# Last attention, second pass: the mask is added in PSUM by VectorE in place of TensorE

## The edit

`attend` gets an argument, `late`: a mask in f32, [128 keys, 256 queries]. Where it is given, `scores_by_key` has no mask matmuls, VectorE adds `late` to each pair of banks in PSUM (128x1024, two per batch), and the exponentials wait for that addition. On VectorE the additions of batch b + 1 stand ahead of the reciprocal of batch b. Only the last attention is given it; the first pass keeps its mask matmuls.

```diff
-def attend(k, a, q, scale, wo, dst, mask=(), row=None, load=None, keys=None, after=None):
+def attend(k, a, q, scale, wo, dst, mask=(), row=None, load=None, keys=None, after=None, late=None):
...
+    masked = k.sig("st_masked")
...
             def scores_by_key(b, x):
                 if b:
                     wait(pe, expd, 2 * b + x - 1)
-                for m, (by_key, ident) in enumerate(mask):
+                for m, (by_key, ident) in enumerate(mask if late is None else ()):
                     for n in range(2):
                         pe.matmul(k.ps[:, 2 * x + n, :].rearrange("p (i n) -> p i n", i=2), ident[:, 0:P],
...
-                                        a.rows(a.queries, g)[:, b * S:(b + 1) * S], start=not mask, stop=True,
+                                        a.rows(a.queries, g)[:, b * S:(b + 1) * S], start=not mask or late is not None, stop=True,
...
+            def add_mask(b):
+                for x in range(2):
+                    st = k.ps[:, 2 * x:2 * x + 2, :].rearrange("p n (i s) -> p (n i) s", i=2)
+                    wait(dve, made, 2 * b + x + 1)
+                    dve.tensor_tensor(st, st, late[:, None, :].to_broadcast([P, 4, S]), ALU.add).then_inc(masked.handle, 1)
+
+            if late is not None:
+                add_mask(0)
             for b in range(B + 1):
+                if late is not None and b + 1 < B:
+                    add_mask(b + 1)
                 if b < B:
                     wait(dve, summed, b + 1)
                     dve.reciprocal(a.inv[:, b % 2, :], k.ps[:, 5, 0:S]).then_inc(inverted.handle, 1)
...
             def exps(b, x):
-                wait(act, made, 2 * b + x + 1)
+                wait(act, made if late is None else masked, 2 * b + x + 1)
...
-        attend(k, a, Queries(k, a, c["a3wq"], None), D ** -0.5, c["a3wo"], k.x, mask3, keys=keys,
+        attend(k, a, Queries(k, a, c["a3wq"], None), D ** -0.5, c["a3wo"], k.x, mask3, keys=keys, late=k.maskT3,
                after=TurnAfter(k, k.x, LN, xs, LN_LN))
```

More of the change, by code:

```diff
@@ L929, in attend @@
                            "recipd", "o_done", "wo_made", "wo_added", "row_based"))
+    masked = k.sig("st_masked")
     counts = {scored: TILES, topped: TILES, turned: TILES, tkept: TILES, made: 2 * B, expd: 2 * B, summed: B, weighed: B,
-              inverted: B, normed: B, out_made: B, added: B, based: 1 if row is not None else 0}
+              inverted: B, normed: B, out_made: B, added: B, based: 1 if row is not None else 0,
+              masked: 2 * B if late is not None else 0}
     base = {s: s.done for s in counts}
```

## What the kernel has to compute

```python
scores = jnp.einsum('bqha,bkha->bqkh', q, k)
scores = scores + mask[None, :, :, None]
attn = jax.nn.softmax(scores * scale, axis=2)
out = jnp.einsum('bqkh,bkha->bqha', attn, v).reshape(b, q_len, d)
return out @ Wout.T
```

## The kernel as it stood

| what | value |
|---|---|
| time, median of 3 runs | 581.47 us (581.32 to 583.78) |
| the profiled execution: its time, its span | 583.46 us, 581.4 us |
| TensorE busy over the span | 473.9 us (82%) |
| VectorE busy over the span | 336.1 us (58%) |
| ScalarE busy over the span | 201.2 us (35%) |
| last attention's second pass | 472.7 to about 501 us |
| granted clock of TensorE, 472.5 to 501 us | 1.00 |
| busy in 484.0 to 489.0 us | TensorE 5.00, VectorE 1.24, ScalarE 2.05 us |
| VectorE in a later batch of the pass | reciprocal 1.76, product 0.42, addition to x 0.41, statistics 0.49 and 0.30 us |
| the variances of a group of tiles, three operations | 0.2 us |
| TensorE in a batch of the pass | mask 1.0 and scores 1.1 us, both twice, sums and values 1.9, projection 0.4 us |

### Profiler output for the unedited kernel

How to read it: one execution, slowest core, us unless ns; L and a number is a source line. 1 busy time by engine, 2 the same in 40 slices (tenths; PEclk the granted TensorE clock), 3 DMA queues, 4 the chain that set the end, 5 groups by cost and what they waited for, 6 DMA issues and landing times. The chain is left out here.

```text
span 581.4 us, 8790 instructions
## 1 busy us (share of the span) xinstructions
PE 473.9 (82%) x3185; PEld 331.9 (57%) x3189; DVE 336.1 (58%) x916; ACT 201.2 (35%) x450; POOL 99.9 (17%) x91
## 2 busy tenths in 40 slices
PE   6898879989996869995659989977997999715970
PEld 5454635466785469995426556564665455514960
DVE  4646759957886324442875566574667633742431
ACT  2362000064640214542316466402223463421540
POOL 6100110032451620002430020030001000250005
PEclk7999879989999769998797989998999999955995
DMA  4796000030000110002182000000000000001012
GB/s 142 309 427 290 1 1 1 0 110 0 1 1 1 37 36 2 1 3 81 28 335 111 1 2 1 1 2 1 0 1 1 2 0 2 1 32 42 1 38 72
DMA packets 7786, 30.78 MB, mean 53 GB/s; under 512 B 896, under 2 KB 5120, under 8 KB 6848
## 3 DMA queue, kind: packets, MB, share of 16 engines
q1 hardware_dynamic: 6720, 28.12, 12.5%
q0 software_dynamic: 1024, 2.10, 1.3%
HBM read 27.59 MB, written 2.62 MB: 52 GB/s over the span
## 5 line engine op out<-in xcount | busy, mean ns | idle before, releaser
L133 PE MATMUL ps<-idle 128*128 128x256 bf16 x301 | 49.2, 309 | 6.2 <-DVE x L561 5.1
L1049 DVE RECIPROCAL work<-ps 128x256 f32<-128x256 f32 x16 | 28.1, 1755 | 43.4 <-PE ps L992 43.4
L1042 DVE TENSOR_REDUCE tops<-ps 128x16 f32<-128x1024 f32 (+1 forms) x32 | 38.9, 1223 | 15.5 <-PE ps L956 15.0
L874 POOL TENSOR_TENSOR small<-small,consts 128x4 f32<-128x4 f32 (+2 forms) x15 | 14.8, 989 | 173.5 <-DVE small L846 132.7
L1847 PE MATMUL ps<-work,wmoe 128*128 128x128 f32 x320 | 42.3, 275 | 0.0
L133 PEld LDWEIGHTS ps<-idle 128*128 128x128 bf16 x301 | 33.6, 115 | 14.3 <-DVE x L561 7.5
L1094 ACT ACTIVATE work<-ps 128x1024 f32<-128x1024 f32 x32 | 32.1, 1022 | 27.5 <-PE ps L978 27.3
L1847 PEld LDWEIGHTS ps<-work,wmoe 128*128 128x128 f32 x320 | 38.9, 192 | 0.0
L1549 DVE SCALAR_TENSOR_TENSOR x<-ps,work,x 128x128 f32<-128x128 f32 x128 | 33.8, 342 | 6.7 <-PE ps L1525 6.5
L1722 POOL DMA_INDIRECT small<-sorted_out,small x16 | 15.2, 952 | 113.2 <-SPq L484 65.2
L1949 DVE TENSOR_TENSOR work<-ps,work 128x256 f32<-128x256 f32 x39 | 16.5, 424 | 28.5 <-PE ps L1858 23.4
(11 more groups left out here) (305 smaller groups left out, 977.9 us busy)
## 6 DMA issues: line engine op xcount, KB each, us to landing
wmoe<-moe_in SPq DMA_DIRECT2D x1, 10752.0 KB, 36.9
wmoe<-moe_in SPq DMA_DIRECT2D x1, 4128.0 KB, 17.4
l1a<-l1a_in SPq DMA_DIRECT2D x1, 2113.5 KB, 11.4
wmoe<-l2f_in SPq DMA_DIRECT2D x1, 1945.0 KB, 7.5
wmoe<-moe_in SPq DMA_DIRECT2D x1, 1536.0 KB, 6.7
wmoe<-l0f_in SPq DMA_DIRECT2D x1, 1232.0 KB, 5.2
work<-sorted_in SPq DMA_DIRECT2D x2, 512.0 KB, 4.0
sorted_out<-work SPq DMA_DIRECT2D x4, 256.0 KB, 2.6
```

The costliest lines, as they stand in the source:

```text
L133: pe.matmul(k.ps[:, bank, col:col + 256], k.idle[:, 0:P], k.idle[:, 0:256], start=True, stop=True)
L1042: dve.tensor_reduce(tops[:, t, :, 0:a.per], k.ps[:, 2 * (t % 2):2 * (t % 2) + 2, :].rearrange("p n (g m s) -> p (n g) m s", g=2, m=a.per), ...
L1049: dve.reciprocal(a.inv[:, b % 2, :], k.ps[:, 5, 0:S]).then_inc(inverted.handle, 1)
```

## A guess before measuring

VectorE was to bound the second pass: additions 6.2, reciprocals 5.3, products 1.3, additions to x 0.8, statistics 1.6, variances 0.2, 15.4 us from 479.65. The last reciprocal comes 3.1 us earlier, giving 578.4 us, range 576.9 to 580.8.

## On the chip

Run time went down by 0.54%.

The changed kernel takes 579.23 us (median of 14 runs, 577.34 to 580.76) against 582.02 us of the kernel before (14 runs, 580.89 to 583.98). The ratio is 0.9946, 95% interval 0.9930 to 0.9962: 3.1 us less, with an interval of 2.2 to 4.1 (the ratio's distance from 1 times 582.02). The profiled execution took 580.43 us; its span is 578.3 us.

What follows compares the result with a forecast made beforehand.

Steps and rivals of the forecast that it cites:

- The bound moves from TensorE to VectorE: Last attention's second pass: 8.3 us of mask matmuls leave TensorE, eight additions join VectorE, which then sets the time.
- An addition of 128x1024 takes 1.24 us: VectorE's mask addition on PSUM, each between scores and exponential: estimated 1.24 us from 415 ns and 691 ns.
- The start is ScalarE's: Start of the second pass: ScalarE's table load, exponential and tops fix the second exponential at 477.50, so it can't move.
- From 479.65 us on the old trace's time: Second pass: VectorE works without a break from about 479.65 to the last reciprocal near 495.05, 15.4 us in all.
- The forecast pass of 22.25 us: Second pass: the last reciprocal was to start near 495.05 in place of 498.19.
- The clock may fall in TensorE's new gaps: Second pass: half clock makes two batches 8.8 us each on TensorE, end near 583.8 us; slower by over 0.5%: 0.08.
- The gap ahead of the last sums: End of the second pass: TensorE was to wait about 3 us before the last sums.
- Every later stage moves along: After the second pass: every later stage moves with the 3.1 us gain, so the kernel ends at 578.4 us.
- the forecast 3.1 us: Whole kernel: gain of 3.1 us, or 0.5%, from the earlier last reciprocal in the second pass.
- my two likeliest outcomes: Whole kernel: faster by over 0.5%, chance 0.50; within 0.5%, chance 0.42.

## Looking back

### Why the prediction was right, and where it was off

**The main cause.** "The pass" is here the time from the last maximum of the first pass (VectorE's last reduction there) to the start of the last reciprocal of the second. It was TensorE's, which waited 0.5 us in it and had 8.3 us of mask matmuls. Taking them away is worth 5.6 us: with no mask in the second pass, neither by TensorE nor by VectorE, it took 19.76 us, against 25.39 before. The additions then make VectorE the limit and take 1.7 us of it back (21.45 us in the traces where TensorE's granted clock stayed at 1.00), and up to 1.4 us more go where that clock fell (22.85 us in the changed kernel's own trace, 0.57 from 476 to 480 us). That leaves 2.5 to 3.9 us of gain in the pass, and 3.1 us (2.2 to 4.1) were measured over all runs. That VectorE's chain is the limit shows in two runs: with every addition made twice the pass grew by 7.8 us and the kernel went from 579.2 to 587.0 us; with the mask matmuls put back beside the additions, so that TensorE is the limit again, the pass took 25.94 us, 0.55 more than before, and the kernel 1.0014 (0.9991 to 1.0037) of the kernel before.

Point by point:

- *The bound moves from TensorE to VectorE.* Right. VectorE's idle time ahead of the reciprocals went from 15.1 to 0.4 us, and TensorE's waits ahead of scores and sums from 0.5 to 4.1 us.
- *An addition of 128x1024 takes 1.24 us, carried on from 415 ns at 256 columns and 691 ns at 512.* Right: 1225 ns. The Trainium skill (VectorE: DVE Perf Modes, the section on the TRN2 errata) gives (N + 151) / 0.96 ns for an f32 addition of two tensors, in a section on operations that read SBUF; by it N = 1024 would take 1224 ns, an estimate. This trace agrees, with scores read from and written to PSUM.
- *The start is ScalarE's (table load, first exponential, copies of the maxima) and can't move.* Right: 4.70 us from last maximum to second exponential before, 4.71 after, and 4.71 with no mask at all. This is also why 8.3 us of matmuls were never worth 8.3.
- *From 479.65 us on the old trace's time, when the second batch's second scores are there, VectorE is busy without a break for 15.4 us, up to the last reciprocal.* The instructions of that chain are the right ones, but its start and its length have errors of opposite sign. Counted from the last maximum, it was to start at 6.85 us (479.65 - 472.80). In the changed kernel it started at 7.91, since eight score matmuls ran at half clock (2.08 for 1.13 us); with the clock at 1.00 it started at 6.96. And the chain itself is shorter: 14.94 us in the changed kernel, 0.35 of them a wait for sums made at half clock, and 14.49 at full clock. The sum of durations took each instruction from start to end, but most start about 0.1 us before the recorded end of the one in front: two additions in a row took 2.36 us, not 2.45. The forecast pass of 22.25 us thus lies between the two that were seen, 21.45 and 22.85, because the two errors partly cancel: in that its nearness is luck.
- *The clock may fall in TensorE's new gaps.* I had it as the way to a slower kernel, at 583.8 us, with two batches at half clock. It did fall in the changed kernel's trace, but for about 3.4 us of the pass, and it was back at 1.00 from 480 us on. That cost 1.4 us of pass. The gap ahead of the last sums, put at about 3 us, was 2.07, and the clock stayed at 1.00 up to 501 us. With idle matmuls in all the new gaps the kernel took 576.8 us, 0.9907 (0.9891 to 0.9924) of the kernel before; that they did it by holding the clock is likely but not shown, since the pass took the same 21.45 us in a trace whose first gaps were not filled.
- *Every later stage moves along.* Only over many runs. In the two traces the routing behind the pass was 1.69 us longer, and the unchanged work ahead of it 2.01 us shorter; that the spans differ by the forecast 3.1 us is partly luck. The median over 14 runs, 579.23 against a forecast 578.4, is the firmer evidence. The forecast was counted from 581.47 us, where 14 runs of the kernel before give 582.02. The gain of 0.54% (0.38 to 0.70) lies across the 0.5% that parted my two likeliest outcomes, so the runs don't decide between them.

### What to carry to other kernels

When work moves off a saturated engine, don't credit its busy time: find the point before which another engine pins the start (here ScalarE's second exponential; 2.7 of the 8.3 us bought nothing) and then add up the receiving engine's own chain from there, start to start. TensorE may run at a lower clock once it gets gaps (0.57 over 4 us in one trace here, 1.00 behind the same gaps in another), and filling its three gaps of 0.8 to 2.1 us with 28 idle matmuls was worth about 0.4% here (0.9907 against 0.9946, 4 and 14 runs, intervals apart). With only the first two filled (0.9921) or only the last (0.9945) the intervals overlap that of the unfilled kernel, so which gap counts is not shown. Compare traces from a mark that both kernels reach by the same work; here the unchanged part ahead of the mark varied by 2.5 us.

### What the runs showed of the hardware that was not expected

- TensorE's granted clock fell to half (1.2 GHz) behind gaps as short as 1.16 and 0.81 us, with TensorE busy for 3.03 of the 4.2 us from 470.8 to 475 us; and behind the same gaps in another kernel's execution it did not (0.57 in 476 to 480 us against 1.00 in 476.4 to 480.5 us). The Trainium skill (TensorE: Matmul & The Clock Gate, What's actually happening) says that the monitor's windows run on by themselves and don't start with the kernel, so that the moment of a change differs from run to run. That the same gaps led to a fall in one execution and to none in another fits this; the windows themselves no trace here shows.
- The stretch from last reciprocal to first rows sent, the same program in all kernels, took from 14.87 to 17.00 us: 14.87 without additions and 14.88 with all gaps filled, where the grant in its second half was 1.00, 15.31 before at 0.77, and 17.00 in the changed kernel at 0.63. In the last, 16 idle matmuls that the kernel makes there in every version, and that take 1.91 us at full clock, took 3.57 us, and the routing's small products stand behind them; the 16 router matmuls ahead of them took 2.58 instead of 1.92 us. Idle matmuls delayed real work where they ran at half clock. The second halves of the stretch, in the kernel before and in the changed one (start:end, length, busy us of TensorE, its weight loads, VectorE, ScalarE and GpSimd, then granted clock, DMA share, GB/s):

```profile
505.80:513.50 7.70, 5.44 (x40) 4.38 (x40) 4.66 (x23) 0.81 (x4) 0.00 (x0) 0.77 0.00 1
```

```profile
501.20:510.60 9.40, 7.14 (x40) 5.58 (x40) 4.68 (x23) 0.86 (x4) 0.00 (x0) 0.63 0.00 1
```

- A VectorE instruction that waits for nothing started about 0.1 us before the recorded end of the one before it: the pairs of additions took 2.36 and 2.33 us for 2 x 1.23. The product, which needs the reciprocal in front of it, started 0.03 us behind its end (490.12 + 1.75 us, then 491.90).
